# Another order of the same stages in a spherical-transform, delta-net and ternary feed-forward kernel

### Which function is being tuned?

```python
# tokenizer: h is (32, 256, 512)
coeff = complex(x[..., 0], x[..., 1]) * sqrt_eig            # (32, 256, 257)
h = irfft(einsum('nlm,mlk->nkm', coeff, pct), n=512)        # Legendre sums, then a Fourier transform

# attention: gated delta net on the normed tokens, one head of 512, T = 256 tokens
xn = layernorm(h)
q, k, v = (silu(causal_conv4(xn @ W.T)) for W in (Wq, Wk, Wv))
beta, g = sigmoid(xn @ Wb.T), -exp(A_log) * softplus(xn @ Wa.T + dt_bias)
for t in range(T):
    S = S * exp(g_t); S = S + k_t (v_t - k_t S) beta_t; o_t = q_t S     # q, k l2-normed
h = h + (rmsnorm(o) * o_norm_w * silu(xn @ Wg.T)) @ Wo.T

# feed-forward: weights rounded to -1, 0, 1 times the mean |w| of each group of 128
yn = layernorm(h)
h = h + (silu(yn @ Q(Wgate).T) * (yn @ Q(Wup).T)) @ Q(Wdown).T          # 512 -> 1408 -> 512
```

### Which lines change?

Only the string changes; it holds the same 417 words before and after. Counted in it: ahead of `z.0` stand 32 `L` in both, 21 `m` and 8 `a` before, 7 `m` and 5 `a` after. Ahead of `yt.0` stand 64 `L` and 20 `a` in both, 24 `m` before and 26 after. After the change the first 18 `L` stand alone at the front, `z.1` follows `z.0` within two words, and `dft0.1 dft1.1` stand behind `xt.0` and not behind `tct2.0`. The order of the later stages differs in details. The diff, cut to the lines up to the first feed-forward piece:

```diff
--- before.py
+++ after.py
 ORDER = """
-L m L L setup m L m L L L m L L m m m L m L L m m L L L m m m L L L L m L m m L L L L m L L m L a L L m m a m L a a L a L a a a
-z.0 a dft0.0 a dft1.0 nx.0 L m a L xt.0 a L k0.0 ba.0 L k1.0 L a z.1 sk.0 bb.0 q0.0 q1.0 a L decay.0 sq.0 L v0.0 L v1.0 L ss.0 L a
-sv.0 kk.0 L a vt.0 norm.0 gk.0 qk.0 L gate1.0 t0.0 gq.0 L ct1.0 L tct1.0 lb.0 a dft0.1 ct2.0 L a tct2.0 a dft1.1 ct3.0 L nx.1 L
-cr.0 gate0.0 tct3.0 xt.1 ct4.0 L k0.1 tct4.0 ba.1 L k1.1 ct5.0 bb.1 q0.1 tct5.0 L q1.1 sk.1 sq.1 L L v0.1 ct6.0 L decay.1 tct6.0
-cr.1 v1.1 w0.0 w1.0 L a oa.0 o.0 L ss.1 og.0 L qk.1 kk.1 ot.0 norm.1 gq.1 L lb.1 gk.1 m L sv.1 h0.0 L L t0.1 h1.0 ln.0 m L vt.1
-ct1.1 L ny.0 gate0.1 tct1.1 yt.0 ct2.1 z.2 m gate1.1 tct2.1 m dft0.2 dft1.2 ct3.1 tct3.1 F nx.2 ct4.1 tct4.1 xt.2 F ct5.1 ba.2
...
+L L L L L L L L L L L L L L L L L L setup L m L m L L L m L L L m L L m L L a a a m a L a L m z.0 a z.1 m dft0.0 dft1.0 a nx.0 m
+m a L L xt.0 dft0.1 a dft1.1 k0.0 L a L a k1.0 a ba.0 L nx.1 q0.0 sk.0 m bb.0 q1.0 L v0.0 L xt.1 L sq.0 v1.0 ss.0 L cr.0 m
+decay.0 m L k0.1 ba.1 L kk.0 lb.0 norm.0 gk.0 a L L t0.0 sv.0 k1.1 ct1.0 m L a tct1.0 m qk.0 q0.1 L ct2.0 gq.0 tct2.0 m a L vt.0
+ct3.0 a m L bb.1 tct3.0 sk.1 q1.1 L ct4.0 tct4.0 L ct5.0 tct5.0 a sq.1 ss.1 m decay.1 m v0.1 L L ct6.0 gate0.0 tct6.0 a m L a m
+oa.0 L w1.0 w0.0 gate1.0 a o.0 L kk.1 og.0 norm.1 gk.1 ot.0 L lb.1 h0.0 L t0.1 m L h1.0 L ln.0 ct1.1 m m L v1.1 tct1.1 qk.1 L m
+gq.1 ct2.1 sv.1 L L ny.0 tct2.1 m vt.1 yt.0 z.2 m gate1.1 ct3.1 cr.1 m F dft0.2 dft1.2 tct3.1 F nx.2 gate0.1 F ct4.1 xt.2 d
+tct4.1 F ba.2 k0.2 ct5.1 k1.2 F d tct5.1 m q0.2 sk.2 F q1.2 bb.2 sq.2 ct6.1 d v0.2 ss.2 F v1.2 d z.3 decay.2 d norm.2 tct6.1
...
 """
```

More of the change, by code:

```diff
@@ L64 @@
-cr.1 v1.1 w0.0 w1.0 L a oa.0 o.0 L ss.1 og.0 L qk.1 kk.1 ot.0 norm.1 gq.1 L lb.1 gk.1 m L sv.1 h0.0 L L t0.1 h1.0 ln.0 m L vt.1
-ct1.1 L ny.0 gate0.1 tct1.1 yt.0 ct2.1 z.2 m gate1.1 tct2.1 m dft0.2 dft1.2 ct3.1 tct3.1 F nx.2 ct4.1 tct4.1 xt.2 F ct5.1 ba.2
-k0.2 k1.2 sk.2 tct5.1 bb.2 q0.2 q1.2 ct6.1 decay.2 tct6.1 v0.2 F v1.2 w0.1 w1.1 m o.1 kk.2 sq.2 oa.1 qk.2 sv.2 og.1 ss.2 m d
-norm.2 z.3 gq.2 gk.2 gate0.2 F m lb.2 dft0.3 d ot.1 m vt.2 r.2 h0.1 d t0.2 m h1.1 ct1.2 F tct1.2 ln.1 dft1.3 gate1.2 ct2.2 F
@@ L68 @@
[L68 to L71, removed]
@@ L72 @@
-d d F d F d F d F F d d F F d F d d F d E d d
+L L L L L L L L L L L L L L L L L L setup L m L m L L L m L L L m L L m L L a a a m a L a L m z.0 a z.1 m dft0.0 dft1.0 a nx.0 m
+m a L L xt.0 dft0.1 a dft1.1 k0.0 L a L a k1.0 a ba.0 L nx.1 q0.0 sk.0 m bb.0 q1.0 L v0.0 L xt.1 L sq.0 v1.0 ss.0 L cr.0 m
+decay.0 m L k0.1 ba.1 L kk.0 lb.0 norm.0 gk.0 a L L t0.0 sv.0 k1.1 ct1.0 m L a tct1.0 m qk.0 q0.1 L ct2.0 gq.0 tct2.0 m a L vt.0
+ct3.0 a m L bb.1 tct3.0 sk.1 q1.1 L ct4.0 tct4.0 L ct5.0 tct5.0 a sq.1 ss.1 m decay.1 m v0.1 L L ct6.0 gate0.0 tct6.0 a m L a m
@@ new lines @@
+oa.0 L w1.0 w0.0 gate1.0 a o.0 L kk.1 og.0 norm.1 gk.1 ot.0 L lb.1 h0.0 L t0.1 m L h1.0 L ln.0 ct1.1 m m L v1.1 tct1.1 qk.1 L m
+gq.1 ct2.1 sv.1 L L ny.0 tct2.1 m vt.1 yt.0 z.2 m gate1.1 ct3.1 cr.1 m F dft0.2 dft1.2 tct3.1 F nx.2 gate0.1 F ct4.1 xt.2 d
+tct4.1 F ba.2 k0.2 ct5.1 k1.2 F d tct5.1 m q0.2 sk.2 F q1.2 bb.2 sq.2 ct6.1 d v0.2 ss.2 F v1.2 d z.3 decay.2 d norm.2 tct6.1
+kk.2 m gk.2 m w1.1 lb.2 dft0.3 w0.1 dft1.3 F o.1 qk.2 gate1.2 t0.2 oa.1 d og.1 ct1.2 nx.3 gq.2 ot.1 tct1.2 m F d ct2.2 m h0.1 m
@@ new lines @@
+tct2.2 sv.2 h1.1 xt.3 F ct3.2 ln.1 F ba.3 tct3.2 ny.1 k0.3 k1.3 ct4.2 vt.2 d q0.3 d sk.3 tct4.2 yt.1 q1.3 v0.3 ct5.2 sq.3
+gate0.2 F m bb.3 d tct5.2 F F v1.3 decay.3 d ct6.2 ss.3 r.2 F d tct6.2 d norm.3 F F w0.2 w1.2 kk.3 o.2 lb.3 gk.3 sv.3 t0.3 qk.3
+oa.2 ct1.3 og.2 d d gq.3 tct1.3 F ct2.3 ot.2 F tct2.3 d F h0.2 h1.2 ln.2 ny.2 ct3.3 d tct3.3 F d ct4.3 d F d tct4.3 yt.2 gate0.3
+ct5.3 F tct5.3 F gate1.3 d vt.3 ct6.3 F tct6.3 r.3 d F d w1.3 w0.3 F oa.3 o.3 d og.3 F d F ot.3 d F d h0.3 F h1.3 ln.3 d F d
@@ L73 @@
+ny.3 F yt.3 d d F F d d F d F d F F d F d F d F d F d F d E d d d
 """
```

### What does the profiler show before the change?

How to read it: one execution, slowest core, us unless ns; L and a number is a source line. 1 busy time by engine, 2 the same in 40 slices (tenths; PEclk the granted TensorE clock), 3 DMA queues, 4 the chain that set the end, 5 groups by cost and what they waited for, 6 DMA issues and landing times.

```text
span 575.6 us, 12574 instructions; the slowest of 8 cores (567.1 to 575.6 us)
## 1 busy us (share of the span) xinstructions
PE 477.9 (83%) x4830; PEld 358.2 (62%) x4830; DVE 332.3 (58%) x855; ACT 295.5 (51%) x821; POOL 232.5 (40%) x310
## 2 busy tenths in 40 slices
PE   0336566564879699999899999999999999999996
PEld 0225444443468587877578876688776777566672
DVE  0423532225357525565476988889835676578674
ACT  1025443235237533476356766576735666556773
POOL 2122541224220342007442177662354555366664
PEclk9965555556979899999898999999999999999999
DMA  8999999998699989689420011100000100000101
GB/s 226 335 333 342 329 336 334 331 335 277 205 326 328 323 308 318 236 302 310 171 76 1 2 38 56 38 2 0 2 2 1 38 1 1 37 2 1 37 2 38
DMA packets 19900, 91.80 MB, mean 159 GB/s; under 512 B 3776, under 2 KB 6208, under 8 KB 11520
## 3 DMA queue, kind: packets, MB, share of 16 engines
q1 hardware_dynamic: 14640, 74.73, 39.0%
q0 software_dynamic: 4240, 13.90, 7.1%
q10 hardware_dynamic: 960, 2.36, 1.4%
HBM read 86.78 MB, written 4.19 MB: 158 GB/s over the span
## 4 chain that ended last, share of the span: by engine, by line
PE 51%; DMA 21%; DVE 11%; ACT 5%; issue 4%; POOL 4%; SPq 2%; ACTq 0%; DVEq 0%; POOLq 0%
DMA table<-in_table 20%; PE bank L529 12%; PE bank L735 10%; PE bank L238 8%; PE bank L749 6%; PE bank L642 2%; PE bank L574 2%; DVE ch_k L1160 2%; PE bank L564 2%; PE bank L687 1%; DVE acc_u L1256 1%; SPq L256 1%; PE bank L675 1%; POOL acc_u L1354 1%; DVE ch_v L1160 1%
## 5 line engine op out<-in xcount | busy, mean ns | idle before, releaser
L238 PE MATMUL bank<-table,x_scaled 128*32 128x128 f32 x2048 | 95.6, 343 | 57.8 <-DMA table<-in_table 41.6
L238 PEld LDWEIGHTS bank<-table,x_scaled 128*32 128x32 f32 x2048 | 73.4, 136 | 73.8 <-issue 72.0
L1365 POOL DMA_DIRECT2D w_raw<-in_w_all x49 | 27.4, 559 | 149.4 <-DVE w_below L1043 99.6
L1354 POOL TENSOR_TENSOR acc_g<-acc_g 128x256 f32<-128x256 f32 x44 | 37.1, 843 | 64.1 <-DVE acc_g L1256 63.9
L735 PE MATMUL bank<-yt_hi,w_ternary 128*128 128x256 f16 x264 | 60.1, 274 | 0.9 <-DVE ch_v L1160 0.8
L735 PE MATMUL bank<-yt_lo,w_ternary 128*128 128x256 f16 x264 | 60.0, 274 | 0.0
L246 ACT ACTIVATE z_stage<-bank 128x512 f32<-128x512 f32 x32 | 19.1, 596 | 74.8 <-PE bank L238 74.7
L1256 DVE SCALAR_TENSOR_TENSOR acc_g<-bank,w_scale,acc_g 128x256 f32<-128x256 f32 x88 | 38.4, 478 | 32.6 <-ACT acc_g L957 32.6
L529 PE MATMUL bank<-xt_hi,wa_hi 128*128 128x256 f16 x192 | 52.4, 273 | 0.0
L529 PE MATMUL bank<-xt_hi,wa_lo 128*128 128x256 f16 x192 | 52.3, 273 | 0.0
L529 PE MATMUL bank<-xt_lo,wa_hi 128*128 128x256 f16 x192 | 52.3, 273 | 0.0
(11 more groups left out here) (212 smaller groups left out, 1166.1 us busy)
## 6 DMA issues: line engine op xcount, KB each, us to landing
table<-in_table SPq DMA_DIRECT2D x64, 1024.0 KB, 9.3
w_raw<-in_w_all POOLq DMA_DIRECT2D x53, 256.0 KB, 7.3
x_in<-in_x SPq DMA_DIRECT2D x1, 2056.0 KB, 12.2
out<-h SPq DMA_DIRECT2D x8, 256.0 KB, 2.1
z<-z_stage SPq DMA_DIRECT2D x112, 16.0 KB
z_tok<-z ACTq DMA_DIRECT2D x3, 512.0 KB, 4.7
dft_sb<-in_dft SPq DMA_DIRECT2D x1, 512.0 KB, 22.3
w_tok<-z ACTq DMA_DIRECT2D x1, 512.0 KB, 9.3
```

The lines of the kernel that those rows point to most:

```text
L238: mm = self.nc.tensor.matmul(out, flat[:, j, m * R:m * R + GROUP], table[:, i, j, :], start=(j == 0 and m > 0), stop=(j == J - 1), tile_po ...
L1354: nc.gpsimd.tensor_tensor(first, first, second, ALU.add).then_inc(sems[f"{kind}_sum"], 1)
L1365: pool.dma_start(raw_of(kind, i), w_all[A_PIECES + i if kind == "m" else i]).then_inc(raw_loaded[n % RAW_RING], 16)
```

### How fast was the old version?

| what | before |
|---|---|
| time, median of 3 runs | 581.04 us (579.16 the lowest) |
| the profiled execution, slowest core's span | 575.6 us (cores 567.1 to 575.6) |
| TensorE (PE) busy | 477.9 us, 83% |
| VectorE (DVE) busy | 332.3 us, 58% |
| ScalarE (ACT) busy | 295.5 us, 51% |
| GpSimd (POOL) busy | 232.5 us, 40% |
| HBM read | 86.78 MB |
| chain that ended last, by engine | PE 51%, DMA 21%, DVE 11%, ACT 5% |
| read-back of unit 0's orders, in that chain | 147.48 us, for 6.04 us |
| last wait for a Legendre table in that chain | 268.78 us, for 6.89 us |

### What was predicted before the run?

The prediction took full DMA queues as the bound until unit 0's orders are read back, and TensorE from then on. It summed 581.0 - 13.4 + 6.5 = 574.1 us and predicted 574 us, range 563 to 587 us.

### Faster or slower?

The kernel now needs 1.0% more time.

| what | before | after |
|---|---|---|
| undisturbed times, us | 579.16, 580.22, 581.04 | 584.23, 584.49 |
| ratio after to before | | 1.010, 95% interval 1.006 to 1.014 |
| span, mean of the 8 cores in the profiled execution | 572.0 us | 577.0 us |
| VectorE busy, whole span | 332.3 us | 339.5 us |

The change makes the kernel 1.0% slower: the loss is well clear of its uncertainty, and small. The five times shown differ by 0.7% in their means (584.4 against 580.1 us), the mean spans by 0.9%. (The median of all four runs after, 593.75 us, lies higher because in two of them some cores of a die ran at a lower clock; those two are left out everywhere here.)

What follows compares the result with a forecast made beforehand.

Steps and rivals of the forecast that it cites:

- That the end is the moment at which unit 0 starts plus TensorE's work from there: From unit 0's orders on, TensorE is nearly always busy (24.0 of 25 us), so its work there sets the end.
- the other side's strongest case: Behind unit 0's start, moved pieces' 23 us on VectorE all delay serial steps: 597 us; slower by over 2% given 0.12.
- Start of unit 0 13.4 us earlier: Ahead of unit 0, 17 pieces of 256 KB (4.5 MB) leave the full DMA queues at 333 GB/s: 13.4 us gained.
- Turning on TensorE, 6.5 us: In the units' stretch, 14 pieces turned by four matmuls each on TensorE, 0.47 us per piece, add 6.5 us.
- The bytes moved later find room: In the units' stretch, at 268 GB/s with a DMA share of 0.78, all the later loads fit in.
- The new order of the unit stages given nothing: In the units' stretch, joining unit 1 closer to unit 0 mainly reorders work of a full engine; counted as nothing.

### Why was the prediction wrong?

The prediction was 574 us, 7 us faster; the kernel became 1% slower, about 584 us. **The main cause of the outcome: 14 feed-forward pieces are now quantized while units 0 and 1 run, and their comparisons on VectorE, with GpSimd's subtraction beside them, hold up the units' serial steps, which stand behind them in VectorE's order.** The stretch from unit 0's first matmul to the first feed-forward matmul is 154.1 us long with these pieces in it (mean of the cores). It is 137.5 us with them, and the three attention pieces that moved along, back ahead of unit 0 and nothing else changed. With VectorE's comparisons of the 14 pieces, and GpSimd's subtraction that follows them, cut to 8 of each 128 columns it is 144.9 us, and the ratio to the kernel before goes from 1.010 to 0.994.

**That the end is the moment at which unit 0 starts plus TensorE's work from there: this step failed for the stretch of units 0 and 1.** It was read off a window of the kernel before in which TensorE was busy 24.0 of 25 us. Over that kernel's whole stretch, on its slowest core, it was busy 132.8 of 146.0 us, and its longest waits were for Legendre tables; the profile names none for VectorE. After the change it waits for VectorE 9.9 us in sum, for ScalarE 4.9 us and for GpSimd 1.6 us, and for no table (what waited, for whom: us in total, times, longest). Before:

```profile
PE bank L238 <- DMA table<-in_table: 8.5, 4, 3.3
```

After:

```profile
PE bank L675 <- DVE inv L1215: 4.1, 2, 3.2
PE bank L705 <- ACT w_tok L925: 3.4, 1, 3.4
...
PE bank L651 <- DVE inv L1208: 2.9, 2, 2.7
```

The step did not survive work added to the engines that feed TensorE. The prediction named just this as the other side's strongest case, at 597 us if all 23 us of the 14 pieces' comparisons delayed the serial steps, and put it at nothing in the sum. With the comparisons and the subtraction narrowed, 9.2 us of the stretch came back: TensorE's idle time fell from 19.5 to 15.0 us and its busy time, for the same matmuls, from 134.6 to 129.9 us, at a granted clock of 0.97 in place of 0.93. ScalarE's sums, narrowed too, gave another 1.5 us. The 23 us were themselves too few: with the pieces in the stretch VectorE is busy 31.4 us more there than with them back ahead of unit 0, and an estimate at the end of this text puts 12 us of that down to instructions that GpSimd's work beside them makes longer.

How it gets there, in the chain of the slowest core after the change (start, duration, what):

```profile
218.40 7.26 DMA w_raw<-in_w_all
...
225.69 1.29 ACT w_above L826 x8
...
227.27 0.69 DVE w_above L1040
227.96 0.60 DVE w_below L1043
...
229.06 1.55 issue
230.60 0.67 DVE gm L1140 x3
231.27 0.40 DVE inv L1215 x2
...
231.72 0.77 PE bank L675 x4
```

A piece's load lands at 225.7 us; ScalarE sums it, VectorE compares it, and only then come VectorE's gate columns of unit 1 and its step of unit 0's triangular inverse, which TensorE waits for. VectorE had itself stood idle 1.5 us for that sum, with the serial steps behind it in its order. The 1.55 us called issue are a gate column (L1140) of 1.68 us, where such a column otherwise takes 0.27 us, while GpSimd's subtraction for the same piece runs beside it until 230.59 us. VectorE's, GpSimd's and TensorE's own views of the same moment, and the windows around it:

```profile
227.00 0.17 DVE L1036 TENSOR_SCALAR w_scale<-w_sum 128x4 f32<-128x4 f32 x1 [1.52 <-ACT w_above L826]
...
229.00 1.68 DVE L1140 TENSOR_SCALAR gm<-cst,small_pairs 128x128 f32<-128x128 f32 x1
```

```profile
229.43 1.16 POOL L1382 TENSOR_TENSOR w_above<-w_above,w_below 128x512 f16<-128x512 f16 x1
```

```profile
227.41 1.08 PE L238 MATMUL bank<-table,x_scaled 128*32 128x128 f32 x32
231.72 0.76 PE L675 MATMUL bank<-inv,w_tok 128*128 128x64 f32 x4 [3.23 <-DVE inv L1215]
```

```profile
218.00:226.00 8.00, 7.63 (x116) 6.76 (x116) 7.07 (x18) 5.35 (x19) 3.94 (x6) 1.00 0.87 295
226.00:234.00 8.00, 4.41 (x56) 3.62 (x53) 6.93 (x21) 3.87 (x13) 2.22 (x3) 0.88 0.98 353
234.00:242.00 8.00, 7.63 (x62) 6.73 (x62) 1.70 (x6) 4.24 (x10) 0.46 (x1) 0.50 0.64 243
```

```profile
230.00:232.00 2.00, 0.28 (x3) 0.28 (x3) 2.00 (x8) 0.00 (x0) 0.59 (x1) 1.00 0.97 377
232.00:234.00 2.00, 1.63 (x10) 1.45 (x9) 2.00 (x6) 0.28 (x1) 0.00 (x0) 0.54 1.03 428
```

TensorE is busy 4.4 of 8 us, and only 0.3 of 2 us between 230 and 232 us. Right behind that the granted clock falls to 0.54, and from 234 to 242 us it is 0.50, the lower of its two levels (1.2 GHz). There TensorE is busy 7.6 of 8 us, but one matmul of the inverse (L685, 128x64) takes 0.42 us in place of 0.28 us between 218 and 226 us. So a wait is paid twice: once as idle time, and once as slower matmuls behind it. The Trainium skill, "TensorE: Matmul & The Clock Gate", section "Part 1: The HAM clock gate", gives 1.2 GHz for an idle and 2.4 GHz for a busy array; the trace agrees with both levels, the low one standing here behind the idle time while the array is busy again.

**Start of unit 0 13.4 us earlier: mis-sized, 9.5 us (mean of the cores).** The bytes did go. Over the cores the gain is 6.7 to 13.6 us. On the slowest core of either kernel the last Legendre step ahead of unit 0 began 11.0 us earlier (129.69 against 140.70 us), but the read-back landed only 6.7 us earlier. Before, ScalarE copied that step's bank out 0.06 us after TensorE had finished; after, 3.2 us later, since attention pieces stood ahead of the copy in its order and it waited 2.2 us for one of their loads. The other 2.4 us to the 13.4 us stay open. After the change:

```profile
133.63 1.30 ACT L819 ACTIVATE wa_hi<-w_raw 128x512 f16<-128x512 f32 x2 [2.16 <-DMA w_raw<-in_w_all]
...
134.84 0.58 ACT L246 ACTIVATE z_stage<-bank 128x512 f32<-128x512 f32 x1
```

**Turning on TensorE, 6.5 us: about right as a term, too small as the whole cost.** The line of the turning is 5.4 us longer in the stretch. With nearly all comparing and summing of the 14 pieces left out, the stretch (143.4 us) is still 5.9 us above that of the kernel with the pieces back; the turning is the likely part of it, but the three attention pieces are in it too and nothing separates them. The whole cost was 16.6 us.

**The bytes moved later find room: right.** With 3.4 MB fewer (the 14 loads cut to 16 KB each) the stretch shrank by only 1.7 us. Those loads landed after 5.3 to 6.4 us in place of 5.9 to 7.6 us (medians of the cores), so this bounds what the bytes cost and not what waiting for a load costs.

**The new order of the unit stages given nothing: nearly right.** With the pieces back ahead of unit 0 the new order is worth a ratio of 0.9965 (0.9943 to 0.9987).

The sum as measured, in means of the cores: 572.0 - 2.0 (unit order) - 9.6 (earlier start) + 16.6 (pieces in the stretch) = 577.0 us.

### What carries over to other kernels?

An engine that is 96% busy in a window is the bound for the work that is there, not for work that is added to its feeders: before moving side work into the stretch of a busy engine, look at which in-order queue it lands in and what serial step stands behind it. Comparisons priced at 23 us of VectorE time, moved into a stretch in which it had 65 us idle, still cost about 9 us.

Of a reordering that bundles two things, time each with the other undone. With the pieces where they were, the new unit order gave 0.35% (0.9965); moving the pieces on top of it took 1.35% (1.010 over 0.9965). The two do not simply add: with the old unit order kept and the same pieces moved, at places chosen by hand, the kernel was 4.8% slower than the kernel before (1.0483).

### What did the runs show of the hardware?

VectorE's quantizing steps take longer where GpSimd works beside them. VectorE's groups of the stretch, after the change (busy us, mean ns):

```profile
L1040 DVE TENSOR_TENSOR w_above<-w_raw,w_half 128x512 f16<-128x512 f32 x19 | 15.8, 831 | 0.7
L1043 DVE SCALAR_TENSOR_TENSOR w_below<-w_raw,w_half 128x512 f16<-128x512 f32 x18 | 15.7, 872 | 0.0
...
L1036 DVE TENSOR_SCALAR w_scale<-w_sum 128x4 f32<-128x4 f32 x19 | 5.8, 304 | 14.5 <-ACT w_above L826 14.2
```

From 30 to 147 us in the same kernel, where pieces are sparse, these three take 692, 684 and 170 ns. The slowest instruction of the second group, with GpSimd's at the same time:

```profile
158.37 1.99 DVE L1043 SCALAR_TENSOR_TENSOR w_below<-w_raw,w_half 128x512 f16<-128x512 f32 x1
...
158.63 1.17 POOL L1382 TENSOR_TENSOR w_above<-w_above,w_below 128x512 f16<-128x512 f16 x1
```

The comparison, 0.68 us when alone, took 1.99 us where GpSimd's subtraction of 1.17 us ran beside it: about the sum of both, 1.85 us. GpSimd's subtraction is not lengthened in turn. The units' own steps are hit too: the gate column of 1.68 us in place of 0.27 us, shown above, stands beside such a subtraction. The Trainium skill, "SBUF — State Buffer", section "SBUF: two separate sides", says that VectorE instructions with two SBUF inputs and GpSimd's share a port pair under an exclusive lock, and that the loser blocks for the whole instruction; this pair agrees in the length. The Trainium skill there gives the ports to the one that starts first. VectorE's record starts 0.26 us before the subtraction's, but GpSimd had been issuing a load just ahead of it since 158.07 us, and the runs do not tell these two apart.

How much it comes to can be estimated from the traces: the time that each VectorE instruction of the stretch took above the lower quartile of those of its line and shapes, summed. It is 15.2 us in the changed kernel, 3.0 us with the pieces back ahead of unit 0, and 6.0 us with the comparisons and the subtraction narrowed (means of the cores).

How much of the 9.2 us that the stretch became shorter by this narrowing is the lengthening, and how much is the comparisons' own time, the runs do not tell apart, as both were narrowed together.
